# Decoder layer on eight cores: unsplit attention scores of the uncentred stream, with the mean taken out by a rank one term

**Profile.** How to read it: one execution, slowest core, us unless ns; L and a number is a source line. 1 busy time by engine, 2 the same in 40 slices (tenths; PEclk the granted TensorE clock), 3 DMA queues, 4 the chain that set the end, 5 groups by cost and what they waited for, 6 DMA issues and landing times.

```text
span 412.1 us, 6611 instructions; the slowest of 8 cores (408.1 to 412.1 us)
## 1 busy us (share of the span) xinstructions
PE 393.0 (95%) x2403; PEld 307.9 (75%) x2403; DVE 353.8 (86%) x532; ACT 327.4 (79%) x422; POOL 62.2 (15%) x77
## 2 busy tenths in 40 slices
PE   3968899999999999999999999999999999999996
PEld 3836577768777877787777877787778777898774
DVE  3448979899999999999999999999999999996452
ACT  1439498999998879997899879987998999862711
POOL 2021008005200122011201111111113101121000
PEclk9998999999999999999999999999999999999969
DMA  7999999999999999997999899989998999586001
GB/s 134 330 340 338 332 339 347 329 340 335 336 341 343 336 326 331 347 333 256 310 348 351 289 311 341 344 285 294 339 340 313 292 340 363 148 214 241 13 0 45
DMA packets 18114, 119.86 MB, mean 291 GB/s; under 512 B 2549, under 2 KB 3279, under 8 KB 4005
## 3 DMA queue, kind: packets, MB, share of 16 engines
q1 hardware_dynamic: 17218, 118.37, 86.4%
q0 software_dynamic: 864, 1.07, 1.1%
HBM read 118.80 MB, written 0.63 MB: 290 GB/s over the span
## 4 chain that ended last, share of the span: by engine, by line
PE 85%; DMA 5%; DVE 3%; SPq 2%; issue 2%; ACT 2%; DVEq 0%
PE proj L413 38%; PE acc L456 19%; PE t_pre L474 6%; DMA raw<-in_w 5%; PE y_ps L554 4%; PE acc L818 2%; PE t_mix L529 2%; PE proj L424 2%; PE seg_ps L540 2%; PE proj L456 2%; PE t_pre L394 2%; PE y_ps L394 1%; PE proj L762 1%; SPq L296 1%; SPq L291 1%
## 5 line engine op out<-in xcount | busy, mean ns | idle before, releaser
L1204 DVE TENSOR_TENSOR w_lo<-raw,w_hi 128x2048 fp32r<-128x2048 f32 x60 | 136.1, 2303 | 10.6 <-ACT w_hi L853 10.6
L853 ACT CAST w_hi<-raw 128x2048 fp32r<-128x2048 f32 x60 | 113.6, 1916 | 11.9 <-DMA raw<-in_w 11.9
L413 PE MATMUL proj<-w_hi,h_hi 128*112 128x512 f32 x240 | 100.0, 417 | 4.7 <-DVE w_lo L1204 4.7
L413 PE MATMUL proj<-w_lo,h_hi 128*112 128x512 f32 x240 | 95.0, 396 | 0.0
L413 PE MATMUL proj<-w_hi,h_lo 128*112 128x512 f32 x240 | 94.9, 395 | 0.0
L1200 DVE SCALAR_TENSOR_TENSOR w_lo<-raw,gnw,w_hi 128x1024 fp32r<-128x1024 f32 x64 | 78.2, 1279 | 0.7 <-ACT w_hi L847 0.7
L847 ACT ACTIVATE w_hi<-raw,gnw 128x1024 fp32r<-128x1024 f32 x64 | 69.8, 1146 | 0.0
L1310 DVE SCALAR_TENSOR_TENSOR conv<-t_pre,par,conv 128x111 f32<-128x111 f32 (+2 forms) x240 | 59.6, 325 | 2.3 <-ACT conv L888 2.2
L374 POOL TENSOR_TENSOR skip<-hid,rows 112x512 f32<-112x512 f32 x16 | 32.7, 2043 | 185.7 <-ACT hid L902 185.7
L413 PEld LDWEIGHTS proj<-w_hi,h_hi 128*112 128x112 f32 x240 | 42.1, 175 | 18.3 <-issue 5.7
L413 PEld LDWEIGHTS proj<-w_lo,h_hi 128*112 128x112 f32 x240 | 42.1, 176 | 14.0
(11 more groups left out here) (212 smaller groups left out, 503.4 us busy)
## 6 DMA issues: line engine op xcount, KB each, us to landing
raw<-in_w SPq DMA_DIRECT2D x108, 1024.0 KB, 15.5
raw<-in_ctx_t SPq DMA_DIRECT2D x1, 1504.0 KB, 9.8
raw<-in_ctx_n SPq DMA_DIRECT2D x1, 1500.0 KB
raw<-in_w SPq DMA_DIRECT2D x1, 512.0 KB, 8.2
decay<-in_x SPq DMA_DIRECT2D x2, 224.0 KB, 4.2
hid<-in_ffn_bias POOLq DMA_DIRECT2D x1, 448.0 KB, 10.1
out_x<-base SPq DMA_DIRECT2D x1, 224.0 KB, 2.4
out_x<-base SPq DMA_DIRECT2D x2, 112.0 KB, 2.0
```

Source lines behind the costliest of these rows:

```text
L413: mm = pe.matmul(dst, l[:, k, :], w(u)[:, cols(j)], start=first and j == 0 and n == 0, stop=last and j == len(k_tiles) - 1 and n == 2)
L853: nc.scalar.copy(hi_of(u)[:], raw_slot(u)).then_inc(hi_done, 1)
L1204: tt(lo_of(u)[:], raw_slot(u), hi_of(u)[:].bitcast(F32), ALU.subtract).then_inc(lo_done, 1)
```

**Timings so far.**

| | us |
|---|---|
| median of 3 runs | 413.76 |
| profiled execution, its own time | 413.91 |
| its span on the slowest core (core 5) | 412.1 |
| span of cores 0 / 1 / 2 / 3 | 411.5 / 411.0 / 410.1 / 408.1 |
| span of cores 4 / 6 / 7 | 408.3 / 410.6 / 410.6 |
| TensorE busy on core 5 | 393.0 (95%) |
| VectorE busy | 353.8 (86%) |
| ScalarE busy | 327.4 (79%) |

**Reference program.**

```python
x = x + mixer(layernorm(x))            # 8 groups, the long part of the kernel
q = layernorm(x)                       # (q - mean) / sqrt(var + 1e-5), over 1024 channels
a = einsum('bqd,bkd->bqk', q, ctx)     # ctx: 8 x 375 x 1024, float32
x = x + einsum('bqk,bkd->bqd', softmax(a), ctx)
z = layernorm(x)
routing = softmax(z @ gate_w.T)        # 8 experts
x = x + (z * (routing @ in_scale) @ sign(weight).T * (routing @ out_scale) + bias)
```

**Modification.**

- The scores are computed from the stream as it stands in `base`, not centred: it is turned in three parts as each is ready, copied to SBUF as float32, and multiplied with the context columns in 8 float32 products, without high and low parts.
- ScalarE sums each context row over its 1024 channels; TensorE turns the sums to a row that is repeated over the tokens; VectorE multiplies it by minus the mean and adds the scores to it (`prob`), from which the maximum and the exponential are taken.
- The context rows are loaded first, and the context columns after them. The splits of the context and of the turned stream are gone.
- `sum_gate` moves behind the scores. The products that fill waits are 0 in place of 14 before the scores, and 3 in place of 6 behind them.
- The products with the scales take 128 rows in place of 8; the rows above 8 of the routing weights are cleared once by GpSimd.
- The first sign of the last weights is taken after the exponential, and the last one after the turned stream of the second norm has been copied.

The names of the semaphores and their counts in the second norm are left out here.

```diff
@@ -47,11 +47,11 @@
 N_UNITS = N_MIX + N_FFN
-WARM_LN1, WARM_SOFTMAX, WARM_LN2, WARM_LOGITS, WARM_ROUTE = 14, 6, 1, 4, 1
+WARM_SOFTMAX, WARM_LN2, WARM_LOGITS, WARM_ROUTE = 3, 1, 4, 1
 QUARTER = HALF // 2
 PIECES = [(0, 2), (2, 4), (4, 8)]
 STORES = [(0, HALF), (HALF, HALF + QUARTER), (HALF + QUARTER, D)]
-CTX_PARTS = [(0, UNIT // LKE), (UNIT // LKE, KD)]
+SPARE_HI = 2
 WARM_START = 5
...
@@ -186,23 +186,19 @@
         c0 = N_MIX % RAW
-        ctx_cols = raw[:, c0 * UNIT:c0 * UNIT + KD * LKE].rearrange("p (k n) -> p k n", k=KD)
-        ctx_rows = raw[0:LC, (c0 + 2) * UNIT:(c0 + 2) * UNIT + CK * D].rearrange("p (c d) -> p c d", c=CK)
-        scales = [raw[0:NE, (c0 + 2 * n + 2) * UNIT - D:(c0 + 2 * n + 2) * UNIT] for n in range(2)]
+        ctx_cols = raw[:, (c0 + 2) * UNIT:(c0 + 2) * UNIT + KD * LKE].rearrange("p (k n) -> p k n", k=KD)
+        ctx_rows = raw[0:LC, c0 * UNIT:c0 * UNIT + CK * D].rearrange("p (c d) -> p c d", c=CK)
+        tall_scales = [raw[:, (c0 + 2 * n + 2) * UNIT - D:(c0 + 2 * n + 2) * UNIT] for n in range(2)]
+        scales = [b[0:NE, :] for b in tall_scales]
         def ffn_slot(f):
             s = (c0 + 4 + f) % RAW
             return raw[:, s * UNIT:(s + 1) * UNIT]
-        def ctx_part(buf, n):
-            lo, hi = CTX_PARTS[n]
-            return buf[(place[N_MIX] + n) % len(buf)][:, 0:(hi - lo) * LKE].rearrange("p (k n) -> p k n", k=hi - lo)
         def ffn_sign(u):
-            return w_hi[(place[u] + len(CTX_PARTS)) % RING_HI][:]
+            return w_hi[(place[u] + SPARE_HI) % RING_HI][:]
...
@@ -237,7 +233,7 @@
-        q_banks, is_banks = [t_pre, y_ps, t_mix], [y_ps, seg_ps, t_mix]
+        x1_banks, is_banks = [t_pre, t_mix, y_ps], [y_ps, seg_ps, t_mix]
...
@@ -269,11 +265,14 @@
         stream_t, centred = conv[:, 0:KD, :], h_all[:]
+        ctx_sum, minus_mean_1, ctx_sum_rows = sb("ctx_sum", [P, CK])[0:LC, :], small[:, 49:50], acc[1][0:S, 0:LK]
+        unread = w_hi[place[N_MIX] % RING_HI][0:LC, 0:D]
         gate_sum, minus_mean, logits = small[:, 40:40 + NE], small[:, 48:49], small[:, 32:32 + NE]
         diag_mean, mean_row = y[:, 0:S], acc[0][:, P:P + S]
         prob = gate[:, 0:LK]
         prob_t = gate_rows[0:LC, HALF:HALF + CK * S].rearrange("p (c i) -> p c i", c=CK)
-        route_t, bias, out_scale = gate_rows[0:NE, HALF + CK * S:HALF + (CK + 1) * S], hid, skip
+        tall_route, bias, out_scale = gate_rows[:, HALF + CK * S:HALF + (CK + 1) * S], hid, skip
+        route_t = tall_route[0:NE, :]
...
@@ -296,9 +295,9 @@
             sp.wait_ge(lo_done, splits(N_MIX - RAW + 1))
+            sp.dma_start(ctx_rows, ctx_n).then_inc(ctx_rows_in, 16)
+            sp.wait_ge(lo_done, splits(N_MIX - RAW + 3))
             sp.dma_start(ctx_cols, ctx_t).then_inc(ctx_in, 16)
-            sp.wait_ge(lo_done, splits(N_MIX - RAW + 3))
-            sp.dma_start(ctx_rows, ctx_n).then_inc(ctx_rows_in, 16)
             for n in range(2):
...
@@ -377,10 +376,11 @@
             group_scale(G - 1)
+            nc.gpsimd.memset(tall_route, 0.0).then_inc(route_cleared, 1)
             pool.wait_ge(y_added, 2 * G)
             pool.dma_start(bias[:], bias_d).then_inc(bias_in, 16)
-            for n, col, count in ((2, 2, 4), (3, 4, 11)):
+            for n, col, count in ((2, 2, 4), (3, 4, 10)):
                 pool.wait_ge(tail_ln, count)
...
@@ -435,6 +435,12 @@
                 project(0, 0, P, range(KD))
+            def turn_x1(n):
+                pe.wait_ge(x1_done, 3 + n)
+                lo, hi = LAST_PARTS[n]
+                turn(x1_banks[n], lambda t: base[:, lo + t * P:lo + (t + 1) * P], (hi - lo) // P, S, S).then_inc(x1_turned, 1)
...
@@ -458,6 +464,8 @@
                         mm.then_inc(x1_out, 1)
+                    if last and n == 1 and bank is last_banks[1]:
+                        turn_x1(0)
                 if not last:
...
@@ -722,7 +730,7 @@
-                pe.matmul(proj[h][0:S, :], route_t, half(scales[1], h), start=True, stop=True).then_inc(os_mm, 1)
+                pe.matmul(proj[h][0:S, :], tall_route, half(tall_scales[1], h), start=True, stop=True).then_inc(os_mm, 1)
...
@@ -746,22 +754,22 @@
+            turn_x1(1)
+            pe.wait_ge(ctx_summed, CK)
+            pe.wait_ge(x1_done, 2)
+            for c in range(CK):
+                mm = pe.transpose(ctx_sum_rows[:, c * LC:(c + 1) * LC], ctx_sum[:, c:c + 1].broadcast_to([LC, S]), ident[0:LC, 0:LC])
+            mm.then_inc(sums_turned, 1)
+            pe.wait_ge(ctx_in, 16)
+            for k in range(KD):
+                for n, (lo, hi) in enumerate(LAST_PARTS):
+                    if k * P == lo:
+                        pe.wait_ge(x1_copied, n + 1)
+                mm = pe.matmul(proj[0][0:S, 0:LKE], stream_t[:, k, :], ctx_cols[:, k, :], start=(k == 0), stop=(k == KD - 1))
+                if k == 1:
+                    turn_x1(2)
+            mm.then_inc(sc_mm, 1)
             sum_gate()
-            keep_warm(y_ps, WARM_LN1)
-            for n, (lo, hi) in enumerate(PIECES):
-                pe.wait_ge(tail_ln, 5 + lo // TPH)
-                turn(q_banks[n], lambda t: y[:, (lo + t) * P:(lo + t + 1) * P], hi - lo, S, S).then_inc(q_turned, 1)
-            for n, (lo, hi) in enumerate(CTX_PARTS):
-                pe.wait_ge(ctx_hi_done, n + 1)
-                pe.wait_ge(ctx_lo_done, n + 1)
-                for k in range(lo, hi):
-                    if k in (0, 2, 4):
-                        pe.wait_ge(q_lo_done, piece_of(k) + 1)
-                    for m, (l, w) in enumerate([(y_hi, w_hi), (y_lo, w_hi), (y_hi, w_lo)]):
-                        mm = pe.matmul(proj[0][0:S, 0:LKE], l[:, k, :], ctx_part(w, n)[:, k - lo, :],
-                                       start=(k == 0 and m == 0), stop=(k == KD - 1 and m == 2))
-            mm.then_inc(sc_mm, 1)
             keep_warm(seg_ps, WARM_SOFTMAX)
...
@@ -800,7 +808,7 @@
                 for t in range(lo, hi):
-                    mm = pe.matmul(piece(is_banks, n)[:, t - lo, :], scales[0][:, t * P:(t + 1) * P], route_t,
+                    mm = pe.matmul(piece(is_banks, n)[:, t - lo, :], tall_scales[0][:, t * P:(t + 1) * P], tall_route,
                                    start=True, stop=True)
...
@@ -833,7 +841,7 @@
                 if u >= N_MIX:
-                    after = u + len(CTX_PARTS) - RING_HI
+                    after = u + SPARE_HI - RING_HI
                     if after == N_MIX - 1:
...
@@ -958,18 +966,19 @@
-            def ctx_high(n):
-                act.wait_ge(ctx_in, 16)
-                act.wait_ge(unit_done, N_MIX + n - RING_HI + 1)
-                lo, hi = CTX_PARTS[n]
-                nc.scalar.copy(ctx_part(w_hi, n), ctx_cols[:, lo:hi, :]).then_inc(ctx_hi_done, 1)
-            def q_high(n):
-                lo, hi = PIECES[n]
-                act.wait_ge(q_turned, n + 1)
-                nc.scalar.copy(y_hi[:, lo:hi, :], piece(q_banks, n)).then_inc(q_hi_done, 1)
+            def sum_ctx(c):
+                act.wait_ge(ctx_rows_in, 16)
+                act.wait_ge(unit_done, N_MIX - RING_HI + 1)
+                if c:
+                    act.wait_ge(ctx_summed, c)
+                nc.scalar.activation(unread, ctx_rows[:, c, :], ACT.Copy, accum_out=ctx_sum[:, c:c + 1]).then_inc(ctx_summed, 1)
+            def copy_x1(n):
+                lo, hi = LAST_PARTS[n][0] // P, LAST_PARTS[n][1] // P
+                act.wait_ge(x1_turned, n + 1)
+                nc.scalar.copy(stream_t[:, lo:hi, :], turned(x1_banks[n])[:, 0:hi - lo, :]).then_inc(x1_copied, 1)
...
@@ -1148,30 +1157,29 @@
             square(G - 1, 1)
-            ctx_high(0)
-            ctx_high(1)
-            q_high(0)
-            q_high(1)
-            q_high(2)
-            split_hi(N_MIX)
-            act.wait_ge(mx_done, 2)
-            nc.scalar.activation(prob, proj[0][0:S, 0:LK], ACT.Exp, bias=small[:, 13:14], scale=small[:, 2:3],
+            for c in range(CK):
+                sum_ctx(c)
+            for n in range(len(LAST_PARTS)):
+                copy_x1(n)
+            act.wait_ge(mx_done, 4)
+            nc.scalar.activation(prob, prob, ACT.Exp, bias=small[:, 13:14], scale=small[:, 2:3],
                                  accum_out=small[:, 14:15]).then_inc(ex_done, 1)
             act.wait_ge(pt_mm, 1)
             nc.scalar.copy(prob_t.rearrange("p c i -> p (c i)"), proj[1][0:LC, 0:CK * S]).then_inc(pt_copied, 1)
-            split_hi(N_MIX + 1)
-            split_hi(N_MIX + 2)
-            split_hi(N_MIX + 3)
+            for f in range(N_FFN - 1):
+                split_hi(N_MIX + f)
             for bank, lo, hi in ((t_pre, 0, 4), (acc[1], 4, 6), (y_ps, 6, 8)):
                 act.wait_ge(z_turned, hi // 2)
                 nc.scalar.copy(stream_t[:, lo:hi, :], turned(bank)[:, 0:hi - lo, :]).then_inc(z_copied, 1)
+            split_hi(N_MIX + N_FFN - 1)
             act.wait_ge(lg_own, 4)
             nc.scalar.activation(small[:, 24:24 + NE], logits, ACT.Exp, bias=small[:, 17:18],
```

(61 more changed lines are left out.)

**Outcome.** Change in run time: -0.77%.

The changed kernel took 410.56 us (median of 4) against 413.62 us, a ratio of 0.9923 with a 95% interval from 0.9903 to 0.9942. It is faster by 0.8%, near the predicted 410.3 us and inside the range. The comparison leaves out executions in which one die ran at a lower clock. The profiled execution took 410.62 us.

The account below looks back on a forecast made before the run. The prediction took the tail, a chain where TensorE, VectorE and ScalarE wait for each other, as the bound. Saving 2.8 us if the clock still drops, 3.9 if not, it gave 410.3 us, range 408.2 to 412.6.

Parts of the forecast that it names:

- The chain to the exponential: Tail, last output product to exponential: scores end 3.4 us earlier, VectorE's addition costs some back; net 2.8 us earlier.
- eight float32 products: Score products in the tail: eight of 376 columns at 0.84 ns a column and pass, about 5.1 us.
- the turning of the first third: Tail: the first two thirds of the stream are turned under the last output product, scores starting about 1 us after it.
- one more pass of VectorE: Before the exponential: VectorE's new addition of 375 columns costs about 0.55 us and a hand-over of 0.05.
- The clock under the sign products: 16 sign products, 5.39 us at half clock before: full-row scale products keep the clock, even chance, about 2 us for core 5.
- two cases: Whole kernel: time falls by 2.8 us if the clock under the sign products still drops, by 3.9 if not.
- the strongest way to end slower: Product with the context rows: clock falls to half, four times 1.29 us, about 5.2 us added, for 415.5 us.
- fewer fillers: Tail: fewer filler products as the condition for half clock under the product with the context rows.
- the second gain: Clock kept under the sign products: slowest core gains less than core 5's 2 us; core 1 spans 411.0 against 412.1.
- The moved loads and signs: Loads in another order and the moved signs: should stay off the tail's chain, no time given.

**Why the prediction was right, and where a step of it missed.**

**The main cause.** Two gains make the 3.1 us. The tail's chain up to the exponential, above all from the last output product to the end of the scores, became 2.95 us shorter on every core (22.06 to 22.11 us before, 19.11 to 19.13 after). And the products with the scales fill all 128 rows, which keeps TensorE's clock under the sign products: these and what follows them took the slowest core 12.82 us in place of 16.08. With the scale products put back to 8 rows the kernel took 0.9989 of the time before (0.9970 to 1.0009), though its chain was just as short: its average core was 1.4 us shorter, but its slowest core entered the tail 1.6 us later, was at half clock under the sign products as before, and lost 1.57 us to half clock in a place where the kernel before had full clock. With the full rows alone, in the old chain, it took 0.9970 (0.9944 to 0.9995), 1.1 us less. Both together give 0.9923.

**The chain to the exponential: forecast 2.8 us, measured 2.95.** The prediction said that the scores would end 6.4 us after the output products in place of 9.86; they ended 5.98 us after them, as they began after 0.71 us and not 1, and the last turning took 0.20 us and not 0.3. Its price for eight float32 products, 5.1 us from another float32 product's time per column, was met by 1.26 + 3.81 = 5.07. It took the turning of the first third as free; that turning stands between the output products and costs 0.29 us. From the end of the scores to the exponential it added 0.60 us for one more pass of VectorE; the stretch grew from 0.85 to 1.49 us, by 0.64. So 3.88 - 0.29 - 0.64 = 2.95.

**The clock under the sign products: forecast an even chance, kept on every core.** Before, the 16 sign products ran at 0.50 on the slowest core and took 5.39 us; after, 3.02. It is the full rows that do it: with 8 rows in the new order the clock fell there on 7 of 8 cores, and with 128 rows in the old order on none. The last stretch of the slowest core went from 16.08 to 12.82 us. Of these 3.26 us, 0.34 came also to cores that had kept their clock (13.16 to 12.82).

**The step that missed.** The prediction's sum offered two cases, 2.8 us if the clock still dropped and 3.9 if not. The clock did not drop under the sign products, and yet the time fell by 3.1, not 3.9. The missing term is a fall of the clock in a new place, under the product with the context rows, on 5 of 8 cores, for 1.43 to 1.70 us each, 1.57 on the slowest. The prediction named this fall as the strongest way to end slower, but priced it at 5.2 us, the whole product at half clock. Half clock held for only about 3 us of it: the four quarters took 2.90, 1.51, 1.29 and 1.29 us, against 1.55 and three times 1.29 at full clock. Its condition was "fewer fillers"; the runs point to what stands in their place. The gate sums, 16 passes of 8 columns, were moved behind the scores. With those same passes 48 columns wide the clock fell on no core and the kernel took 0.9866 of the time before, where the changed kernel beside it took 0.9898. Whether fillers put back beside the narrow sums would also have kept the clock was not run.

That the total came out so near is partly luck, for 3.9 us was also too little for a clock that holds. With the sums 48 columns wide it held in both places, and the kernel took about 5.5 us less than before (0.9866, 0.9842 to 0.9889). The prediction had sized the second gain at 1.1 us, from the span of one core that had kept its clock; with the full rows alone it was 1.1 us indeed, which with the 2.95 us of the chain makes 4.1. The rest lies within the intervals of the two ratios, and no run says more of it. So one term too small and one term missing worked against each other.

The Trainium skill, page "TensorE: Matmul & The Clock Gate", section "Part 1: The HAM clock gate", says that the array's clock has two levels, 1.2 and 2.4 GHz, set by how busy TensorE was, and ties the lower one to idleness. The two levels agree with this trace, whose steady stretches read 0.50 or 1.00. Idleness alone does not explain the falls: from the end of the scores to the product with the context rows, a stretch of 3.45 us, TensorE was busy for 2.75 us on core 0 of the changed kernel, which lost its clock there, and for the same 2.75 us in the kernel with wider sums, which kept it. The measurement decides: busy time is not what told the two apart. One fall in the runs does follow idleness: with 7 fillers of 448 columns in place of the gate sums, one core waited for the context rows, TensorE was busy there for 2.90 of 6.00 us, and the clock read 0.73 in these and 0.50 in the 2 us behind them.

**The moved loads and signs: forecast off the chain.** That held in the profile after: no core waited for the context or for the last weights. It does not hold in every execution, since ScalarE's sums now need the context rows before the scores' maximum: with the gate sums made wider, an edit that touches no load, core 0 waited 3.2 us for that load and had its exponential 1.8 us late. The stretch from the exponential to the scales, which holds three of the four signs and the copies, was 12.51 us where the clock held, against 12.47 to 12.49.

What stays open: why the new order with 8 rows lost the clock under the sign products on 7 cores where the old order lost it on 5, why its slowest core entered the tail later, and which cores are hit in an execution.

**What to carry to other kernels.**

A gain in a serial tail is only worth what TensorE's clock leaves of it, so read the granted clock of every core behind the edit, not only where the edit is. Small helper products, of 8 rows or 8 columns here, cost little themselves, and the half clock in the work behind them cost a core 1.4 to 3 us; try them with all 128 rows, or with columns that nobody reads, where that is nearly free. Price a change core by core between fixed marks of the chain: the stretches agreed to 0.05 us, while the slowest core's entry into the tail moved by more than 1 us between executions.

**What the runs showed of the hardware that was not expected.**

- TensorE at half clock while the profile calls it fully busy. In the run with the scales back on 8 rows the window from 396 to 402 us reads 6.00 us busy of 6.00 and a clock of 0.50.
- Forty more columns are nearly free in small float32 products: 16 passes of 8 columns take 1.65 us, 16 of 48 columns 1.68 us.
- Eight rows are no cheaper than 128, and here they were dearer. The first four weight loads of the input scales take 0.52 us either way. The Trainium skill, page "TensorE: Matmul & The Clock Gate", section "LDWEIGHTS (loading the stationary operand)", says that the time of a weight load goes by its columns and not by its rows, and the trace agrees. The four passes of the output scales and the eight sign products behind them took 1.90 and 2.05 us with the scales on 8 rows, 1.72 and 1.87 on 128, at full clock both times. The sign products are the same in both; what makes them slower behind 8 rows was not taken apart.
- A load to 125 partitions keeps few DMA engines busy and can land very late. On core 0 of the changed kernel the context rows were issued at 342.50 us and nothing more before 352.30. From 348 to 353 us, with the weights issued before them landed or nearly so, the DMA share was 0.29 to 0.40, at 123 to 152 GB/s; the five us from 342 to 347 had 0.99 and 388 GB/s. The Trainium skill, page "DMA: Bandwidth & Descriptors", section "Why a DMA increments its semaphore by 16 and not by 1", says that a transfer is spread over the largest number of engines up to 16 that divides the slowest dimension of both its sides. For 125 that would be 5 of 16, a share of 0.31, an estimate from that page, and the trace agrees. In the profile with the wider gate sums they came too late for ScalarE on two of 8 cores, by 3.2 us on core 0 and by 0.5 on core 7. Core 0, from the chain (start us, us, what) and then from the waits (us in total, times, longest):

```profile
340.57 27.43 DMA raw<-in_ctx_n
...
371.75 0.53 PE acc L762 x3
```

```profile
ACT w_hi L976 <- DMA raw<-in_ctx_n: 3.2, 1, 3.2
```

The last output product ended there at 369.93 us and the exponential started at 379.16, 9.23 us later in place of 7.47. In the profile with 7 wide fillers in place of the gate sums core 4 waited 5.0 us in the same way, and its scores behind the wait ran partly at half clock (window, us, busy time and instructions of TensorE, its weight loads, VectorE, ScalarE and GpSimd, granted clock, DMA share, GB/s):

```profile
372.00:378.00 6.00, 2.90 (x11) 1.56 (x10) 2.92 (x8) 4.11 (x8) 0.81 (x2) 0.73 0.85 289
378.00:380.00 2.00, 2.00 (x6) 1.22 (x5) 0.00 (x0) 0.13 (x1) 0.00 (x0) 0.50 0.33 137
```

A layout of the rows that uses more engines was not tried.
